# Turning tile 2 in the second chunk of tile 1, and the context's part moved behind tile 0's lookups

### Which function is being tuned?

```python
e = stack([tbl_f[ids[:, f]] for f in range(39)], axis=1)      # [1024, 39, 16]
h, outs = e, []
for W in (W0, W1):                                            # 128 outputs each
    Wr = W.reshape(128, 39, h.shape[1])
    h = einsum('bfd,bqd,hfq->bhd', e, h, Wr)
    outs.append(h)
z = concatenate(outs, axis=1).sum(axis=2)                     # [1024, 256]
h = concatenate([z, dense_ctx], axis=1)                       # context: 16 columns
h = relu(h @ W_top1 + b_top1)                                 # 512
h = relu(h @ W_top2 + b_top2)                                 # 256
y = h @ W_top3                                                # [1024, 1]
```

### Which lines change?

`lot_slot` gives every tile from 2 on the same place: its four lots are turned in the four slots of the second chunk of the tile before. ScalarE triples tile 2 (in its two parts) at the end of tile 1's first chunk instead of in its third. At the start ScalarE squares the ids of tiles 0 and 1 ahead of all copies of the context's part, and TensorE does all 8 of its matmuls behind tile 0's lookups.

```diff
         def lot_slot(t, c, slot):
-            if t + 1 < TILES:
-                if t == 1:
-                    return {(2, 3): 0, (3, 0): 1, (3, 1): 2, (3, 2): 3}.get((c, slot))
-                if t > 1 and c == 1:
-                    return slot
-            return None
+            return slot if 1 <= t < TILES - 1 and c == 1 else None
...
         # ScalarE, start
-            act.wait_ge(ctx_loaded, 16 * 3)
-            for m in range(M1 // 128 // 2):
-                copy_given(m)
             act.wait_ge(numbers_loaded, 16)
             for t in range(HOT_EARLY):
                 measure_first(t)
-            for m in range(M1 // 128 // 2, M1 // 128):
+            act.wait_ge(ctx_loaded, 16 * 3)
+            for m in range(M1 // 128):
                 copy_given(m)
...
         # ScalarE, chunk (t, c)
-                if t == 1 and c == 2:
-                    triple_part(t + 1, False)
-                    triple_part(t + 1, True)
...
-                if c == 0 and SPLIT_TILES <= t + 1 < TILES:
+                if c == 0 and HOT_EARLY <= t + 1 < SPLIT_TILES:
+                    triple_part(t + 1, False)
+                    triple_part(t + 1, True)
+                elif c == 0 and SPLIT_TILES <= t + 1 < TILES:
                     triple_rows(t + 1, 0)
                     triple_rows(t + 1, 1)
...
         # TensorE, start
-            pe.wait_ge(ctx_loaded, 16 * 3)
-            for m in range(M1 // 128 // 2):
-                given(m)
             first_eight(0)
             first_ten(0)
-            for m in range(M1 // 128 // 2, M1 // 128):
+            pe.wait_ge(ctx_loaded, 16 * 3)
+            for m in range(M1 // 128):
                 given(m)
             first_eight(1)
             first_ten(1)
```

### What does the profiler show before the change?

How to read it: one execution, slowest core, us unless ns; L and a number is a source line. 1 busy time by engine, 2 the same in 40 slices (tenths; PEclk the granted TensorE clock), 3 DMA queues, 4 the chain that set the end, 5 groups by cost and what they waited for, 6 DMA issues and landing times.

```text
span 457.9 us, 9612 instructions
## 1 busy us (share of the span) xinstructions
PE 427.5 (93%) x4208; PEld 400.4 (87%) x4208; DVE 198.7 (43%) x276; ACT 144.2 (31%) x191; POOL 230.2 (50%) x220
## 2 busy tenths in 40 slices
PE   2799899999972999999999999999999999999988
PEld 1465898899872999999999999999999999999977
DVE  0388672761303552376046804572356426433100
ACT  1553055201540133333233423323331343203211
POOL 5777787877777777787778577730000000000000
PEclk9987899999995699999999999999999999999989
DMA  7932631450016320652056203620162006300000
GB/s 247 388 133 54 165 92 26 132 151 8 8 34 193 102 63 8 175 147 65 8 133 181 72 7 91 199 67 29 52 194 65 1 15 183 115 1 1 1 1 0
DMA packets 20608, 41.31 MB, mean 90 GB/s; under 512 B 7870, under 2 KB 11493, under 8 KB 20438
## 3 DMA queue, kind: packets, MB, share of 16 engines
q1 hardware_dynamic: 13014, 37.49, 26.7%
q0 software_dynamic: 6912, 1.78, 4.0%
q10 hardware_dynamic: 640, 1.42, 0.9%
HBM read 14.31 MB, written 0.00 MB: 31 GB/s over the span
## 4 chain that ended last, share of the span: by engine, by line
PE 86%; ACT 2%; DVE 2%; SPq 1%; DMA 1%; issue 0%; ACTq 0%
PE h1t_ps L690 43%; PE top_ps L732 16%; PE gram_ps L722 8%; PE work_ps L805 3%; PE work_ps L786 3%; PE top_ps L749 3%; PE work_ps L797 2%; PE gram_ps L703 2%; PE top_ps L741 1%; PE top_ps L742 1%; SPq L253 1%; DVE prods L558 1%; DMA source_sb<-x_sb 1%; PE top_ps L756 1%; PE work_ps L710 1%; ACT thrice_sb L384 1%
## 5 line engine op out<-in xcount | busy, mean ns | idle before, releaser
L324 POOL DMA_INDIRECT rows_sb<-tbl,ids_sb x216 | 230.0, 1065 | 72.1 <-issue 65.2
L690 PE MATMUL h1t_ps<-w_sb,prods 117*128 117x128 f32 x1736 | 216.6, 280 | 12.2 <-DVE prods L558 12.0
L690 PEld LDWEIGHTS h1t_ps<-w_sb,prods 117*128 117x128 f32 x1736 | 204.2, 194 | 18.0 <-issue 8.8
L558 DVE TENSOR_TENSOR prods<-source_sb,x_sb 117x512 f32<-117x512 f32 x64 | 58.9, 953 | 63.3 <-PE h1t_ps L690 35.5
L732 PE MATMUL top_ps<-gram,w_sb 128*128 128x128 f32 x624 | 72.7, 279 | 1.4 <-ACT gram L357 1.4
L732 PEld LDWEIGHTS top_ps<-gram,w_sb 128*128 128x128 f32 x624 | 71.9, 196 | 1.5 <-ACT gram L357 1.5
L357 ACT ACTIVATE gram<-gram_ps 128x1280 f32<-128x1280 f32 x32 | 39.6, 1236 | 70.6 <-PE gram_ps L722 70.6
L558 DVE TENSOR_TENSOR prods<-source_sb 117x1024 f32<-117x1024 f32 x64 | 58.4, 953 | 0.0
L346 ACT ACTIVATE h1t_sb<-h1t_ps 128x512 f32<-128x512 f32 x31 | 18.5, 597 | 98.3 <-PE h1t_ps L690 95.3
L722 PE MATMUL gram_ps<-spread,h1t_sb 32*128 32x80 f32 x1024 | 37.2, 283 | 0.7 <-ACT h1t_sb L346 0.7
L722 PEld LDWEIGHTS gram_ps<-spread,h1t_sb 32*128 32x128 f32 x1024 | 32.3, 190 | 4.7 <-ACT h1t_sb L346 0.9
(11 more groups left out here) (73 smaller groups left out, 283.6 us busy)
## 6 DMA issues: line engine op xcount, KB each, us to landing
source_sb<-x_sb SPq DMA_DIRECT2D x154, 156.0 KB
hot_near<-hot_ids SPq DMA_DIRECT2D x6, 640.0 KB, 3.9
rows_sb<-tbl,ids_sb POOLq DMA_INDIRECT x216, 6.2
w_sb<-w SPq DMA_DIRECT2D x1, 2496.0 KB, 17.8
source_sb<-x_sb SPq DMA_DIRECT2D x22, 78.0 KB
prods<-hot_ids SPq DMA_DIRECT2D x2, 640.0 KB, 7.9
prods<-hot_ids SPq DMA_DIRECT2D x2, 512.0 KB, 9.1
hot_tab_sb<-hot_tab ACTq DMA_DIRECT2D x1, 644.0 KB, 10.9
```

Of the source, the lines that this page charges most:

```text
L324: pool.indirect_dma_start(rows_sb[t % 2][:, f, :], None, tables[f], bass.IndirectOffsetOnAxis(ap=ids_sb[:, t, f:f + 1], axis=0))\
L558: dve.tensor_tensor(to[0:ROWS, k:k + many, :], part[0:ROWS, low:low + many, :], one.to_broadcast([ROWS, many, CHUNK]), ALU.mult).then_inc( ...
L690: last = pe.matmul(h1t_ps[n % 2][:, g, :], at, w0_sb[0:rows_of(k), k, :], start=(k == 0), stop=(k == NP - 1))
```

### How fast was the old version?

| | |
|---|---|
| time, median of 3 | 463.38 us |
| the profiled execution: time, span | 459.69 us, 457.9 us |
| TensorE busy / VectorE / ScalarE / GpSimd | 427.5 / 198.7 / 144.2 / 230.2 us |
| share of TensorE in the chain that ended last | 86% |
| first layer's matmuls (L690) waiting for VectorE's products | 12.0 us |
| gathers: number, median time from issue to landing | 216, 6.2 us |
| ScalarE squares tile 0's and 1's ids (4 operations) | from 15.88 us, busy 4.68 us |
| TensorE begins tile 0's lookups | 18.24 us |

### What happened to the run time?

Faster: a run takes 4.9% less time than it did.

The kernel after takes 439.75 us (median of 4 runs, 439.45 to 444.53); the kernel before, run beside it, 463.36 us (462.58 to 466.09). The ratio is 0.951, with a 95% interval of 0.945 to 0.958: 23.6 us less, where some 16 were forecast. The profiled execution took 440.04 us (span 438.2), against 459.69 before: there the gap is only 19.7 us, and the 4 us between the two gaps turn out to be part of the story.

A forecast was written before the change was run, and what follows sets the result against it. The prediction took TensorE to bound the kernel, busy for 93% of the span. Saving 16.3 us (10.8 idle, 5.5 slow clock) less a 0.7 us wait took 463.4 to about 447.5 us, range 443.5 to 452.5.

The forecast's parts named there:

- The main cause: At tile 2's start: TensorE stood idle for want of tile 2's source rows; turning tile 2 two chunks earlier saves 16.3 us.
- some 8 us: At tile 2's start: how long its transfers and products would be ready before TensorE comes to tile 2.
- The hole: Ahead of and behind tile 2's first products: 10.8 us idle plus 5.5 us of slow clock, 16.3 us to go.
- The low clock: Until 157.6 us: granted clock of 0.50 makes 11.1 us of work out of about 5.6, another 5.5 us lost.
- The feared wait for the gathers: At tile 2's first turn: TensorE waits about 0.7 us, as ScalarE triples tile 2 only after its last gather lands.
- about nothing: At the start: gain expected from earlier tile 0 lookups, with all eight context matmuls now ahead of tile 1's lookups.
- any gain given back to the gather: After the start: whatever the new order gained would be lost again to the gather, which GpSimd paces.

### Why was the prediction right in kind and too small?

It forecast 447.5 us (443.5 to 452.5) and faster; the kernel took 439.75.

**The main cause was named, and holds.** Before, tile 2 was turned so late that its source rows reached VectorE when TensorE had already run out of work. Turning it in the second chunk of tile 1 alone, with the start left as it was, took 443.92 us against 462.46: 18.5 of the 23.6 us. That it is the arrival of the rows was shown by holding back tile 2's transfers alone, with the turns early: 459.78 us, nearly all of it lost again. The reserve is smaller than the "some 8 us" of the prediction: in the kernel after VectorE makes tile 2's first products from 126.53 to 130.7 us, behind its other work, and TensorE comes to them at about 131.9.

**The hole was undersized, 16.3 us where the traces show 18.1.** The prediction added 10.8 us of idle time from two windows and 5.5 us, half of the 11.1 us of work at a granted clock of 0.50. From TensorE's first-layer matmuls ahead of the second chunk of tile 1 to those behind tile 2's first lookups, the same 403 matmuls took 53.17 us before and 35.09 after. Of the 18.1 us between them 11.8 were idle and not 10.8: the windows began at 130 us and so left out TensorE's 1.07 us of waiting for ScalarE's tripling at 124.76. The other 6.2 us, and not 5.5, are work at 1.2 instead of 2.4 GHz, a granted clock of 0.5 instead of 1.00; the prediction counted, for one, the few matmuls (0.77 us) that ran at half clock inside the hole as work that would stay.

**The low clock was TensorE's own idleness.** The prediction took this for granted. With the hole of the kernel before filled by 62 useless matmuls the granted clock stayed at 1.00 there and the time fell from 462.37 to 456.63 us. With 46, which in the traced execution left gaps of 0.97 and 0.42 us, it fell to 0.5 behind them, and the median over ten runs was 460.74 only. The Trainium skill ("TensorE: Matmul & The Clock Gate", Part 1: The HAM clock gate) says that the clock of the array is gated by how busy TensorE has lately been, between 1.2 and 2.4 GHz; these runs agree.

**The feared wait for the gathers did not come.** The prediction had TensorE wait 0.7 us at the first turn, because the last gather of tile 2 would land 6.2 us (the page's median over all 216) after its issue; its own figures give 0.5 us, and its sum 447.8 rather than 447.5. In the trace after, that gather was issued at 100.36 us and ScalarE began to triple at 102.84, 2.5 us later. The 6.2 us do not fit the packets of the trace either: the gathers' queue has 6,912, taken as 32 to a gather in order, and in the kernel before the median from the start of a gather's issue to the end of its last packet is 2.7 us. ScalarE did stand idle for these gathers, 5.4 us in all, but TensorE, in the second layer of tile 0, did not need it.

**The step that failed is the start: "about nothing", and any gain given back to the gather.** The start alone took 459.49 us against 462.46 before, 3.0 us less; put on top of the early turn it took the time from 443.92 to 439.75, 4.2 us (runs of two sessions, whose kernel before differed by 0.9 us). The prediction's argument was that all eight context matmuls now stand ahead of tile 1's lookups. They do, and they run in part at half clock (10.76 us), but they end at 28.80 us, while before, tile 1's lookups waited for VectorE until 30.50. VectorE was late because its work on tile 0's lookups could begin only when ScalarE had squared the ids, behind four copies of the context's part; squared from 6.46 us instead of 15.88, tile 0's lookups begin at 11.62 instead of 18.24, where it is now their tables that they wait for. The last gather of tile 2 hardly moved (100.36 us instead of 100.67), as the prediction had it, but its rows were tripled 2.0 us before TensorE came to them, so nothing downstream took the gain back. Of the 7.7 us by which the gain exceeds the forecast, the start is 3 to 4, the hole 1.8 and the wait 0.7; the last 1 to 2 us are no more than runs of one kernel differ by, and stay open.

**The durations came from a lucky execution.** All of them were read from one profiled execution of 459.69 us, and were taken off a timed median of 463.38. Seven traces show where such a difference arises. At the second chunk's sums, the mark of the start, the four with the old order are at 64.80 (the profile before), 68.97, 69.46 and 68.07 us; the three with the new order at 63.24, 66.63 and 61.34. From 30 to 70 us the mean granted clock was 0.87, 0.75, 0.74 and 0.75 in the first four and 0.89, 0.77 and 0.93 in the others. The profile before was the fastest start of its kind by more than 3 us. Comparing it with the profile after shows 1.56 us for the start; the averages, 67.8 and 63.7, show 4.1, in line with the timed 3.0 and 4.2, though the two groups overlap. In the same traces tile 1's lookups begin at 29.85 to 31.48 us with the old order and at 28.30 to 28.80 with the new, so about 2 us are order, and the rest goes with the higher clock; whether the order brings that clock too, seven traces do not show. The end of the kernel is a second such place: behind tile 2's first lookups the seven take 298.6 to 301.6 us.

### What carries over to other kernels?

Price a hole from the first matmul of the work it interrupts to the first one that runs at full pace again, with every small wait on the way, and add the low clock inside it and behind it: here idle time cost 11.8 us and the clock another 6.2. Where TensorE still waits here and there early in a kernel, one trace's clock is one draw of several (a mean of 0.74 to 0.87 from 30 to 70 us in four traces of the same order); look for what the order changes in the rows that do not depend on it (here, when the lookups can begin) before calling the part worth nothing. In a queue that runs in order, put first the work whose result starts the longest chain: the squares ahead of the copies, and the turn of the next tile ahead by as much as issue and landing of its transfers take.

### What did the runs show of the hardware that was not expected?

In one traced execution gaps of 0.97 and 0.42 us within 2.5 us, behind 10 us of unbroken matmuls, were followed by a granted clock of 0.5 for 7 us of work (153.4 to 160.4 us), almost as costly as the idle hole itself (52.17 us from the first-layer matmuls ahead of tile 1's second chunk to those behind tile 2's first lookups, against 53.17). Without the gaps, and with the same transfers, the clock stayed at 1.00. Short gaps do not always end so: at the end of the kernel TensorE waits 0.69 and then 1.36 us in each of seven traces, and the 78 matmuls behind took 8.97 us at a granted clock of 1.00 in two of them, and 10.3 to 11.9 us, in part at low clock, in the other five.

The same instructions in the same order reached the same point of the start between 64.80 and 69.46 us. The Trainium skill (the same page and section) says that how many matmuls run slow at a kernel's start varies from run to run, and the traces here agree.
